# Two rows written out instead of a row loop, and x loaded ahead of each row

**Profiler page.** The page is one execution under the profiler, slowest core; times in us unless marked ns, Lnnn a source line. Parts: engine busy times, 40 slices in busy tenths (PEclk is TensorE's granted clock), DMA queues, the critical chain, the costliest instruction groups (busy, mean ns, idle before and its releaser), DMA issues. The chain is left out here.

```text
span 2015.0 us, 33167 instructions
## 1 busy us (share of the span) xinstructions
PE 1738.0 (86%) x12188; PEld 956.3 (47%) x12196; DVE 1368.7 (68%) x2953; ACT 1053.4 (52%) x1845; POOL 243.9 (12%) x389
## 2 busy tenths in 40 slices
PE   7778989989998998977767898988999899898777
PEld 5633337534443753436453343753444376343646
DVE  6658835388884648838755883538888464883876
ACT  6443664436667433655444366443666743365544
POOL 0020220000000001125142022000000000123514
PEclk9987999979999997998887899997999999799888
DMA  7046010311100136000103600031110013600010
GB/s 230 29 120 92 2 38 9 100 50 35 35 3 4 43 103 89 2 1 1 32 23 109 103 2 24 22 97 53 35 32 5 2 45 92 100 2 1 1 31 22
DMA packets 60669, 91.59 MB, mean 45 GB/s; under 512 B 12724, under 2 KB 46564, under 8 KB 59748
## 3 DMA queue, kind: packets, MB, share of 16 engines
q1 hardware_dynamic: 60504, 89.42, 18.5%
HBM read 65.04 MB, written 23.56 MB: 44 GB/s over the span
## 5 line engine op out<-in xcount | busy, mean ns | idle before, releaser
L1559 DVE TENSOR_REDUCE mx<-ps 128x1 f32<-128x512 f32 (+4 forms) x1248 | 731.8, 645 | 140.3 <-PE ps L1329 114.7
L1537 ACT ACTIVATE probs<-ps 128x1024 f32<-128x1024 f32 (+3 forms) x640 | 492.1, 824 | 358.8 <-PE ps L1354 259.1
L1323 PE MATMUL ps<-arena_k,arena_q 61*128 61x512 bf16 (+7 forms) x1536 | 423.4, 351 | 22.9 <-DVE mx L1559 15.0
L1354 PE MATMUL ps<-arena_q,arena_k 99*128 99x512 bf16 (+7 forms) x1536 | 342.8, 332 | 17.7 <-DMA arena_q<-mT 7.4
L1387 PE MATMUL ps<-probs,v_aug 128*9 128x512 f32 (+7 forms) x2560 | 272.3, 498 | 13.0 <-ACT u_sb L1525 11.5
L1323 PEld LDWEIGHTS ps<-arena_k,arena_q 96*128 96x128 bf16 (+1 forms) x1536 | 128.8, 100 | 321.1 <-DVE mx L1559 230.0
L1329 PE MATMUL ps<-masks 64*128 64x128 bf16 (+5 forms) x1120 | 193.4, 243 | 0.0
L1354 PEld LDWEIGHTS ps<-arena_q,arena_k 99*128 99x128 bf16 (+1 forms) x1536 | 116.8, 97 | 124.2 <-ACT probs L1537 43.8
L680 ACT ACTIVATE sd<-var 128x1 f32<-128x1 f32 x144 | 29.2, 203 | 227.7 <-DVE var L633 227.7
L1329 PEld LDWEIGHTS ps<-masks 64*128 64x128 bf16 (+1 forms) x1120 | 102.7, 104 | 36.6 <-issue 7.9
L1600 DVE RECIPROCAL rec<-ps 128x16 f32<-128x16 f32 x64 | 16.1, 251 | 152.4 <-PE ps L1396 152.4
(11 more groups left out here) (189 smaller groups left out, 2964.0 us busy)
## 6 DMA issues: line engine op xcount, KB each, us to landing
parts_scratch<-arena_q SPq DMA_DIRECT2D x30, 384.0 KB, 3.9
arena_q<-parts_scratch SPq DMA_DIRECT2D x72, 128.0 KB, 8.0
wL_lo<-wlo_scratch SPq DMA_DIRECT2D x4, 2144.0 KB, 7.8
parts_scratch<-attn_tok SPq DMA_DIRECT2D x12, 384.0 KB, 2.7
arena_k<-parts_scratch SPq DMA_DIRECT2D x12, 384.0 KB, 7.2
wA<-in_wA SPq DMA_DIRECT2D x3, 1024.0 KB, 7.5
arena_q<-parts_scratch SPq DMA_DIRECT2D x48, 64.0 KB, 2.7
arena_k<-parts_scratch SPq DMA_DIRECT2D x12, 256.0 KB, 8.9
```

Of the source, the lines that this page charges most:

```text
L1323: mm = pe.matmul(bank[:, h, :], aug_q[r0:r0 + rows1, s, t // 4, slot + h, t % 4 * P:(t % 4 + 1) * P], aug_k[r0:r0 + rows1, s, half, slot + ...
L1354: return pe.matmul(ps[:, bank + a, 0:N], aug_k[r0:r0 + rows2, s, j // 4, slot, j % 4 * P:(j % 4 + 1) * P], aug_q[r0:r0 + rows2, s, c, slot ...
L1537: act.activation(prob(i)[:, :, 0:N], ps[:, b:b + 2, 0:N], ACT.Exp, scale=scale).then_inc(exp_done, 1)
L1559: dve.tensor_reduce(mx[:, g % 2, half, t, h0:h0 + per], ps[:, bank, 0:per * n].rearrange("p (h n) -> p h n", h=per), AX, ALU.max).then_inc ...
```

**Old kernel.**

| | before |
|---|---|
| time, median of 3 (lowest to highest) | 2015.16 us (2013.95 to 2021.14) |
| the profiled execution | 2016.65 us, span 2015.0 us |
| PE busy | 1738.0 us (86%) |
| DVE busy | 1368.7 us (68%) |
| ACT busy | 1053.4 us (52%) |
| first start of an x load, first and second row | 99.61 us, 1058.67 us |
| mean granted TensorE clock | 0.935 |

**Task.**

```python
def reference(x, ...):        # x: (2, 1024, 256) f32
    x = x + attn_a(layernorm(x), lora_start_indices, ...)   # 16 heads, rope, multi-LoRA
    x = x + lut_ffn(layernorm(x), lut, ...)
    x = x + attn_b(layernorm(x), ...)                       # 32 heads, forget gates
    x = x + lut_ffn(layernorm(x), lut, ...)
    x = x + attn_c(layernorm(x), ...)                       # 16 heads, biases
    x = x + ternary_ffn(x, W_fc, W_proj)
    x = x + scan_block(x, gamma, beta, ...)
    x = x + ternary_ffn(x, W_fc, W_proj)
    return x
```

**Patch.** The row is now a Python number, and the segments are emitted twice. The first row's x is loaded in the prologue as one DMA. In the last segment of the first row, SyncE waits for each tile's store to land and then loads the second row's tile into the same place; at the segment's end it waits for all eight. attA no longer loads x or waits for it (kind "there"). The barriers and the clearing of semaphores that stood at the end of each pass stand once, at the end of the kernel; between the rows, as between all other segments, SyncE clears the old semaphores when the next segment begins.

```diff
@@ prologue, SyncE
                     lo.sp(sp)
+                    sp.dma_start(x[:], tokens(0)).then_inc(x_first, 16)
                     for r, (c0, n) in enumerate(rounds):
...
                     sp.wait_ge(ld_small, 16 * len(small))
+                    sp.wait_ge(x_first, 16)
@@ row_tiles
+        def tokens(row):
+            return io["x"][row].rearrange("(t p) n -> p t n", p=P)
...
             def sp(sp):
-                if kind == "load":
-                    xi = io["x"][bass.ds(row, 1), :, :].rearrange("o (t p) n -> p (o t) n", p=P)
-                    for t in range(TILES):
-                        sp.dma_start(x[:, t, :], xi[:, t, :]).then_inc(x_in[t], 16)
                 if norms == 0:
-                    xo = out[bass.ds(row, 1), :, :].rearrange("o (t p) n -> p (o t) n", p=P)
+                    xo = out[row].rearrange("(t p) n -> p t n", p=P)
                     for t in range(TILES):
                         sp.wait_ge(x_new, t + 1)
                         sp.dma_start(xo[:, t, :], x[:, t, :]).then_inc(stored, 16)
+                        if row + 1 < BATCH:
+                            sp.wait_ge(stored, 16 * (t + 1))
+                            sp.dma_start(x[:, t, :], tokens(row + 1)[:, t, :]).then_inc(x_next, 16)
                     sp.wait_ge(stored, 16 * TILES)
+                    if row + 1 < BATCH:
+                        sp.wait_ge(x_next, 16 * TILES)
...
                 def residual(t):
-                    if kind == "load":
-                        dve.wait_ge(x_in[t], 16)
+                    if kind == "there":
                         return
@@ the rows
-        with nc.Fori(0, BATCH) as row:
+        for row in range(BATCH):
...
-            nc.all_engine_barrier()
-            engines = [nc.sync, nc.scalar, nc.vector, nc.gpsimd, nc.tensor]
-            for i, s in enumerate(old):
-                engines[i % len(engines)].sem_clear(s)
-            old.clear()
-            nc.all_engine_barrier()
+        nc.all_engine_barrier()
+        engines = [nc.sync, nc.scalar, nc.vector, nc.gpsimd, nc.tensor]
+        for i, s in enumerate(old):
+            engines[i % len(engines)].sem_clear(s)
+        old.clear()
+        nc.all_engine_barrier()
```

More of the change, by code:

```diff
@@ L256, in prologue @@
             with Phase(nc, old) as ph:
-                ld_small, ld_idx, ld_fc, idx_clear, id_ready = [ph.sem(n) for n in ("ld_small", "ld_idx", "ld_fc", "idx_clear", "id_ready")]
+                ld_small, x_first, ld_idx, ld_fc, idx_clear, id_ready = [ph.sem(n) for n in ("ld_small", "x_first", "ld_idx", "ld_fc", "idx_clear", "id_ready")]
                 lut_parts, diag_ready, hit_ready, decoding, kept_hi, kept_lo, lo_stored = [
@@ L503, in _, with row_tiles @@
                         turn_weights(1, j)
-        def row_tiles(ph, name, kind, w=None, bias=(), norms=1, split=None, before=None, row=None, hidden=None):
+        def tokens(row):
+            return io["x"][row].rearrange("(t p) n -> p t n", p=P)
+        def row_tiles(ph, name, kind, w=None, bias=(), norms=1, split=None, before=None, row=0, hidden=None):
             LATE = 2 if norms == 2 else 3
             sem = lambda s: ph.sem(f"{name}_{s}")
-            x_in = [sem(f"x_in{t}") for t in range(TILES)] if kind == "load" else None
             turned_in, attnT_ready, po_ready, x_new = sem("turned_in"), sem("attnT_ready"), sem("po_ready"), sem("x_new")
@@ L519, in row_tiles @@
             var_ready, sd_ready, n_ready = ([sem(f"{s}{j}") for j in range(2)] for s in ("var_ready", "sd_ready", "n_ready"))
+            x_next = sem("x_next") if norms == 0 else None
             lag = 2 + norms
@@ L597, in pe @@
                         late(pe)
-                    if kind != "load" and t < TILES:
+                    if kind != "there" and t < TILES:
                         project(t)
@@ L1683, in build, with attention_segment @@
         EARLY_JOBS = 2
-        def attention_segment(name, first_rows, d, w, ffn=False, row=None, **kw):
+        def attention_segment(name, first_rows, d, w, ffn=False, **kw):
             with Phase(nc, old) as ph:
-                r1 = row_tiles(ph, f"{name}_r1", **first_rows, split=(lx_hi, lx_lo) if ffn else None, row=row)
+                r1 = row_tiles(ph, f"{name}_r1", **first_rows, split=(lx_hi, lx_lo) if ffn else None)
                 if ffn:
@@ L1807, in build @@
         prologue()
-        with nc.Fori(0, BATCH) as row:
+        for row in range(BATCH):
             segments = [
-                lambda: attention_segment("attA", {"kind": "load"}, 16, wA, row=row, scale=0.25, rope=True),
+                lambda: attention_segment("attA", {"kind": "there"}, 16, wA, scale=0.25, rope=True),
                 lambda: attention_segment("attB", {"kind": "attn", "w": wA}, 8, wB, ffn=True, scale=8.0 ** -0.5, gates=True, rows=HALF_ROWS),
```

**Estimate beforehand.** The prediction took the wait for x where each row begins as the removable cost: 3.2 (first row) + 6.5 (between rows) + 0.3 (end) = 10 us of 2015.16, so 2005 us, range 2001 to 2010.

**After the run.** Change in run time: -0.35%.

| | before | after |
|---|---|---|
| time, median of 17 (lowest to highest) | 2016.81 us (2012.4 to 2021.64) | 2009.25 us (2004.41 to 2014.53) |
| ratio, 95% interval | | 0.9965 [0.9954, 0.9977] |
| profiled execution, span | 2016.65 us, 2015.0 us | 2009.08 us, 2007.4 us |
| PE, DVE, ACT busy | 1738.0, 1368.7, 1053.4 us | 1739.9, 1369.1, 1052.5 us |

The kernel became 0.35% faster, between 4.6 and 9.3 us of 2016.81. The busy times of VectorE and ScalarE are the same within 0.9 us, and TensorE's is 1.9 us longer: what went is waiting.

A forecast was written before the change was run, and what follows sets the result against it.

The forecast's parts named there:

- First row: From the prologue's end to ScalarE's first root: x already there lets statistics start at about 98.2 us, giving back 3.2 us.
- The 0.3 us at the end: At the kernel's end one jump goes, some 0.3 us.
- The prologue: Before the first row: the added x load runs long before the prologue's last stores and was counted as costing nothing.
- Between the rows: Second row's statistics start at about 1054.3 us, after the last reload lands, instead of 1060.77: 6.5 us gained.
- The term: SyncE's store and reload in turn between the rows: about 2.2 us a tile, against store bursts of about 1.9.
- the turn-taking: SyncE waits for each store, reloads the place, then takes the next store; the barrier then waits for the last reload.
- The loop's end: Between the rows: 9.95 us for two barriers, clears, the jump back and the load, all leaving the path.
- Inside the rows: Nothing inside a row is touched, so the two rows cost what they cost.
- The forecast's way to a slower kernel: Store and reload slow each other to about 4 us a tile: 2019 us; slower by over 0.5% had chance 0.04.

**Why the prediction was partly right.**

The prediction: 10 us of gain, 3.2 where the first row begins, 6.5 between the rows, 0.3 at the end, nothing lost in the prologue, nothing changed inside a row. Measured: 0.35%, or 7.1 us of 2016.81 (0.9965 [0.9954, 0.9977]). The time, 2009.25 us, fell in the range near its upper end of 2010; the gain was forecast too large, and what came, a change within 0.5%, had the smaller chance (0.46 against 0.50).

**The main cause** is that the rows no longer wait for their x, and the loop's end is gone. From one row's last addition to the next row's first normalised tile it took 11.87 us and takes 7.80; from the prologue's end to the first normalised tile it took 5.55 and takes 1.73. With the end's 0.19 that is 8.1 us. Traces of the parts split it: with the rows written out and each row's x still loaded at its start, these three stages fall from 20.9 to 17.8 us; with the first row's load in the prologue as well to 14.9; with the reload behind the stores, the change itself, to 12.8. The times of these kernels do not resolve such steps (ratios 0.9971, 0.9964 and 0.9965 to the kernel before, with intervals that overlap).

**First row: right in itself.** From the barrier to ScalarE's first root it was forecast 3.2 us shorter and became 3.2 us shorter (4.50 to 1.29). The 0.3 us at the end, for which the forecast named no row, came out at 0.2 (3.44 to 3.25; in second traces 3.49 to 3.16).

**The prologue: the step that failed first.** It was forecast to end where it did, "I count nothing for it". It ends 2.6 us later. The load is not to blame: with the rows written out and no load of x in the prologue it still ended at 100.20 us, against 98.05 and 98.09 in two traces of the loop. What differs is the granted clock of TensorE: after the same 2.07 us pause it stays at 1.00 from 40 to 44 us with the loop, and is 0.57 to 0.62, the 1.2 GHz level for most of that stretch, in all five traces without it. A second stretch at that level, which all have, begins near 68 us and lasts until about 75 with the loop and until 77 or 78 without. Each costs about as much: behind the first pause the same 54 matmuls take 14.54 us instead of 12.92, and the 16 behind the second pause 6.66 instead of 5.26. These are 3.0 us, and the changed kernel's TensorE leaves the first pause 0.40 us sooner, so that 2.6 remain. Why the pause costs the clock in one program and not in the other is open: with the rows written out alone the prologue's own code is that of the loop kernel. TensorE leaves the first pause 0.4 us sooner in the changed kernel and 0.8 us sooner in the one written out alone; whether that matters was not tested.

**Between the rows: right in kind, mis-sized.** Forecast was that the next row starts when the last reload has landed; it does. The term was 2.2 us for a store and a reload in turn; it measured 2.69, 18.85 us for seven steps, and the gap of VectorE became 6.12 us instead of the 3.5 that the forecast implied (1054.3 - 1050.82). Six of the seven steps took 2.15 to 2.48 us, as a store behind a reload lands in 1.9 to 2.1 us instead of 1.7; the third took 4.62, in the second trace 4.13. The forecast allowed 15.7 us for the seven steps (1033.79 to 1049.5; seven of 2.2 would be 15.4). Of the 3.1 us more that they took, the one long step makes 2.4. That it repeats is shown, its cause is not. With each reload taken one store later, nothing else changed, VectorE's gap was 0.40 us and the kernel took 2001.18 us (ratio 0.9916 [0.9897, 0.9935]). So the turn-taking, which the forecast named, eats most of what the reload could give: from the last addition to the next normalised tile it was 9.97 us without a reload, 7.80 with it and 2.08 with it one store later, so that it gave 2.2 us of a possible 7.9.

**The loop's end: not split by the forecast.** With the rows written out and each row's x loaded at its start, VectorE's gap fell only from 9.95 to 7.83 us: GpSimd passes the barrier after 0.28 us instead of 3.56, but SyncE clears the semaphores alone, in 5.4 us, ahead of its loads. In the loop all five engines shared the clearing. In the changed kernel the clearing still takes SyncE 5.9 us, and costs nothing because x is there. These are the first instructions after the jump in the kernel before:

```profile
1054.38 0.31 POOL L1224 MEMSET v_aug<- 128x128 f32 x1 [18.61 <-POOLq L1823]
1057.12 1.28 ACT L680 ACT_TABLE_LOAD   x1 [19.74 <-issue]
1058.67 4.61 SPq L533 DMA_DIRECT2D x<-in_x  x8
```

ScalarE's came 2.74 us behind GpSimd's, where the two start together in the first row (98.11 and 98.09). SyncE's first load came 1.55 us behind ScalarE's, as in the first row (99.61 and 98.11). So the 9.95 us are 3.56 to GpSimd, 2.74 of this late start, 1.55 from there to SyncE's first load and 2.10 to that load's landing. Nine packets of instruction fetch ran between 1047 and 1064 us, one in the changed kernel. The Trainium skill (Runtime: NRT & Kernel Launch, "Instruction fetch mechanics") says that a jump to code outside the fetched window has to wait for a fetch; these rows agree, though no run shows that the fetch is what the two engines waited for.

**Inside the rows: forecast unchanged, and open.** The traces of the written-out kernels show 1889.2 to 1894.6 us there, both of the loop 1896.1 to 1896.2. That is 1.5 to 7 us less, and two traces of the same changed kernel differ by 4.7. Most of that spread is in one place: from attC's start (GpSimd's first v_aug in it) to the last addition a row takes 401.2 to 401.6 us or 402.9 to 403.3, in single rows of the loop and of the written-out kernels alike, and both rows of the changed kernel's first trace took the longer time, both of its second the shorter, 3.6 us in all. For the change itself no share of the rows is needed: 8.1 us at the seams less 2.6 in the prologue are 5.5, within the timed 4.6 to 9.3. For the rows written out alone it is: the stages give 3.0 us and the prologue takes 2.1, but the timed gain is 3.4 to 8.5. Nothing here shows what makes it.

The forecast's way to a slower kernel, turns of 4 us a tile throughout, was real for one step of seven.

**What to carry to other kernels.**

When a buffer is drained and refilled in place by one queue of instructions, let the refill trail the drain by a slot: waiting for each store before the next step makes the landing time the pace (2.4 us a tile here, 2.7 with the one slow store), while trailing by one kept the 1.9 us of the producer. A wait that a change moves off the path should be looked for at the next barrier: whichever engine arrives last there sets the price. Writing out the rows moved what a 2.07 us pause of TensorE cost at the granted clock, in a prologue whose own code it left alone; so a stage that the diff does not touch belongs in the sum's check.

**What was not expected of the hardware.**

The place where the clock falls repeats from run to run for one program: it first falls between 68 and 69 us in both traces of the loop and between 40 and 41 in both of the changed kernel. The prologue ended at 98.05 and 98.09 us in two traces of the loop, at 100.67 and 100.70 in two of the changed kernel. The third store, too, is slow in both traces of the changed kernel, with 4.2 and 3.7 us to landing. The DMA view of its step, and of the step after it, in the first trace (queue: packets, MB, share; then issues with us to landing):

```profile
q8 instruction: 1, 0.02, 1.3%
...
out_x<-x SPq DMA_DIRECT2D x1, 128.0 KB, 4.2
...
out_x<-x SPq DMA_DIRECT2D x1, 128.0 KB, 2.1
```

In both traces the slow step is the one with a packet of instruction fetch among its transfers. In the kernel with the reload one store later such a packet also ran in that stretch, and its stores landed in 1.8 us at most; so the fetch as the cause is only a guess.
